# Heat stage: the first product streams rows of A in 512 columns over eight PSUM banks, and its sum is turned back

### Which function is being tuned?

```python
def _L3_gnn_ref(x, evals, evecs, t):                    # evecs is adj
    t_eff = jnp.clip(t[0], 1e-08, None)
    x_spec = jnp.einsum('nk,nc->kc', evecs, x)          # first half: A^T x
    coefs = jnp.exp(-evals * t_eff)[:, None]
    out = jnp.einsum('nk,kc->nc', evecs, coefs * x_spec)  # second half: A (coefs * x_spec)
    return out
...
x = _layernorm(x + _L3_gnn_ref(x, L3_gnn_evals, adj, L3_gnn_t), axis=-1)
```

### What does the change do?

The first half now loads 128 rows of A at a time. Each of the 32 tiles of x is the weight of eight products, whose moving data are 512 columns of the row block; each goes to a PSUM bank of its own, so that after 32 tiles the eight banks hold x_spec transposed, features on the partitions. ScalarE copies the banks to SBUF (`specT`), TensorE transposes the 32 blocks of 128 x 128 back into PSUM, and VectorE scales them by `coef` into `spec`, which now lies in the buffer of `xw`. The second half computes what it did; its first product waits for the scaled blocks four by four, and its sums go to banks 0 and 1 instead of 6 and 7.

```diff
--- before.py
+++ after.py
@@ -1478,7 +1478,7 @@
                 wgt = [sb(f"wgt2_{i}", [P, CH], c=cl) for i in range(2)]
                 rec = sb("rec", [P, 1], c=cl)
                 coef, teff = sb("coef", [P, NT], c=cl), sb("teff", [P, 1], c=cl)
-                spec = xhT
+                specT, spec = xhT, xw
                 Q = NCH
 
                 s_w, s_c, s_ta, s_fa, s_xe, s_xo, s_tr, s_ev = [sem(f"cos_{k}") for k in (
@@ -1490,6 +1490,7 @@
                 s_ln, s_x3 = sem("cos_ln_steps"), sem("cos_normed")
                 heat_in = [[sem(f"heat{half}_blk_in{i}") for i in range(RING)] for half in range(2)]
                 s_sum, s_out_of = [[sem(f"heat{half}_{k}") for half in range(2)] for k in ("summed", "read")]
+                s_spT, s_turned = sem("heat_specT"), sem("heat_spec_psum")
                 s_co, s_coef = sem("heat_exponent"), sem("heat_coef")
                 s_st4, s_ln4, s_x4, s_out = [sem(f"heat_{k}") for k in ("stats", "ln_steps", "normed", "stored")]
 
@@ -1534,7 +1535,7 @@
                                 sp.wait_ge(s_b, (NT - RING + t + 1) * Q)
                             else:
                                 sp.wait_ge(s_sum[0], t - RING + 1)
-                            sp.dma_start(blk[u][:, :], adjC[t]).then_inc(heat_in[0][u], 16)
+                            sp.dma_start(blk[u][:, :], adj[bass.ts(t, P), :]).then_inc(heat_in[0][u], 16)
                         tiles(sp, columns, RING)
 
                         def rows(t, u, r):
@@ -1603,24 +1604,39 @@
                                 weighted_sum(t, u, q)
                         cos_tiles(pe, body)
 
-                        for half, operand in enumerate((x, spec)):
-                            def product(t, u, r):
-                                pe.wait_ge(heat_in[half][u], r * 16 + 16)
-                                wait_from(pe, s_out_of[half], t - 1)
-                                first = isinstance(t, int) and t == 0
-                                for j in range(NT):
-                                    if first and half == 0 and j % 4 == 0:
-                                        pe.wait_ge(s_x3, j // 4 + 1)
-                                    if first and half == 1 and j == NT - 1:
-                                        pe.wait_ge(s_out_of[0], j + 1)
-                                    last = nc.tensor.matmul(ps[:, 6 + u % 2, 0:D], blk[u][:, j * P:(j + 1) * P],
-                                                            operand[:, j * P:(j + 1) * P], start=(j == 0),
-                                                            stop=(j == NT - 1))
-                                last.then_inc(s_sum[half], 1)
-
-                            if half == 1:
-                                pe.wait_ge(s_out_of[0], NT - 1)
-                            tiles(pe, product, RING)
+                        def project(t, u, r):
+
+                            pe.wait_ge(heat_in[0][u], r * 16 + 16)
+                            first = isinstance(t, int) and t == 0
+                            if u == 0:
+                                pe.wait_ge(s_x3, r + 1)
+                            for g in (6, 7, 0, 1, 2, 3, 4, 5):
+                                if first and g == 4:
+                                    pe.wait_ge(s_res, NT)
+                                last = nc.tensor.matmul(ps[:, g, :], x[:, bass.ts(t, P)], blk[u][:, g * 512:(g + 1) * 512],
+                                                        start=first, stop=True, skip_group_check=True)
+                            last.then_inc(s_sum[0], 1)
+                        for t in range(NT):
+                            project(t, t % RING, t // RING)
+                        for g in range(NT // 4):
+                            pe.wait_ge(s_spT, g + 1)
+                            for k in range(4):
+                                t = 4 * g + k
+                                last = nc.tensor.transpose(ps[:, g, k * P:(k + 1) * P], specT[:, t * P:(t + 1) * P],
+                                                           ident[:, :])
+                            last.then_inc(s_turned, 1)
+
+                        def product(t, u, r):
+                            pe.wait_ge(heat_in[1][u], r * 16 + 16)
+                            wait_from(pe, s_out_of[1], t - 1)
+                            first = isinstance(t, int) and t == 0
+                            for j in range(NT):
+                                if first and j % 4 == 0:
+                                    pe.wait_ge(s_out_of[0], max(j + 4, 8))
+                                last = nc.tensor.matmul(ps[:, u % 2, 0:D], blk[u][:, j * P:(j + 1) * P],
+                                                        spec[:, j * P:(j + 1) * P], start=(j == 0), stop=(j == NT - 1))
+                            last.then_inc(s_sum[1], 1)
+                        tiles(pe, product, RING)
 
                     @block.scalar
                     def _(act):
@@ -1655,6 +1671,10 @@
                                 nc.scalar.activation(expd[q % 2][:, :], tnh[q % 2][:, :], ACT.Exp,
                                                      scale=8.0).then_inc(s_r, 1)
                         cos_tiles(act, body)
+
+                        act.wait_ge(s_sum[0], NT)
+                        for g in range(NT // 4):
+                            nc.scalar.copy(specT[:, g * 512:(g + 1) * 512], ps[:, g, :]).then_inc(s_spT, 1)
 
                         def store(t, u, r):
                             act.wait_ge(s_x4, t + 1)
@@ -1750,8 +1770,8 @@
                         dve.wait_ge(s_coef, 1)
 
                         def scale(t, u):
-                            dve.wait_ge(s_sum[0], t + 1)
-                            nc.vector.tensor_scalar(spec[:, bass.ts(t, P)], ps[:, 6 + u % 2, 0:D], coef[:, bass.ds(t, 1)],
+                            dve.wait_ge(s_turned, t // 4 + 1)
+                            nc.vector.tensor_scalar(spec[:, t * P:(t + 1) * P], ps[:, t // 4, (t % 4) * P:(t % 4 + 1) * P], coef[:, bass.ds(t, 1)],
                                                     None, ALU.mult).then_inc(s_out_of[0], 1)
                         for t in range(NT):
                             scale(t, t % RING)
@@ -1765,7 +1785,7 @@
                                 dve.wait_ge(s_ln4, t * (ROOT_STEPS + 2) + step[0])
                             dve.wait_ge(s_sum[1], t + 1)
                             xt, pair = x[:, bass.ts(t, P)], moments[:, 2 * u:2 * u + 2]
-                            nc.vector.tensor_tensor(xt, xt, ps[:, 6 + u % 2, 0:D], ALU.add).then_inc(s_out_of[1], 1)
+                            nc.vector.tensor_tensor(xt, xt, ps[:, u % 2, 0:D], ALU.add).then_inc(s_out_of[1], 1)
                             dve.wait_ge(s_out_of[1], t + 1)
                             link(nc.vector.bn_stats(stats[:, 6 * u:6 * u + 6], xt))
                             link(nc.vector.bn_aggr(pair, stats[:, 6 * u:6 * u + 6]))
```

### What did one profiled run look like?

How to read it: one execution, slowest core, us unless ns; L and a number is a source line. 1 busy time by engine, 2 the same in 40 slices (tenths; PEclk the granted TensorE clock), 3 DMA queues, 4 the chain that set the end, 5 groups by cost and what they waited for, 6 DMA issues and landing times. The chain is left out here.

```text
span 2787.6 us, 56918 instructions
## 1 busy us (share of the span) xinstructions
PE 2523.4 (91%) x23725; PEld 2474.9 (89%) x23725; DVE 1651.9 (59%) x2502; ACT 1294.4 (46%) x1426; POOL 735.1 (26%) x748
## 2 busy tenths in 40 slices
PE   4899899995629999999999997859999999999999
PEld 3889879995529999999999997759999999999999
DVE  5884323323869999999999994754444442001334
ACT  4763130001248888888888883255555551000000
POOL 2552000000086676767766650000000000000000
PEclk8999989997969999999999999879999999999999
DMA  9595457762233434343434330234334436787885
GB/s 374 226 338 212 154 202 268 255 257 81 98 138 145 163 136 169 123 182 123 179 126 156 150 123 25 82 153 147 131 145 150 151 139 228 297 293 292 303 307 190
DMA packets 54512, 516.57 MB, mean 185 GB/s; under 512 B 6497, under 2 KB 16257, under 8 KB 24193
## 3 DMA queue, kind: packets, MB, share of 16 engines
q1 hardware_dynamic: 49456, 512.81, 49.1%
q10 hardware_dynamic: 4944, 2.25, 0.3%
HBM read 506.50 MB, written 8.54 MB: 185 GB/s over the span
## 5 line engine op out<-in xcount | busy, mean ns | idle before, releaser
L1132 PE MATMUL banks<-hW,wgt 128*128 128x128 f32 x6144 | 770.8, 279 | 0.0
L1132 PEld LDWEIGHTS banks<-hW,wgt 128*128 128x128 f32 x6144 | 718.2, 192 | 0.0
L1223 POOL TENSOR_SCALAR row<-row 128x1024 f32<-128x1024 f32 x128 | 462.7, 3631 | 118.2 <-POOLq L919 106.7
L1067 DVE SCALAR_TENSOR_TENSOR wgt<-banks,at 128x1024 f32<-128x1024 f32 x384 | 451.8, 1213 | 29.1 <-ACT banks L1196 28.9
L1049 DVE CUSTOM_DVE_ANT_0 score<-row,ebc 128x4096 f32<-128x4096 f32 x96 | 425.0, 4430 | 6.7 <-ACT score L1172 6.7
L1196 ACT ACTIVATE banks<-banks 128x1024 f32<-128x1024 f32 x384 | 382.0, 1007 | 100.9 <-PE banks L1122 97.2
L1172 ACT ACTIVATE score<-score,stats 128x4096 f32<-128x4096 f32 x96 | 355.6, 3704 | 26.9 <-DVE stats L1049 26.9
L1738 DVE TENSOR_TENSOR wgt<-expd,blk 128x1024 f32<-128x1024 f32 x128 | 156.8, 1225 | 261.6 <-ACT expd L1655 235.8
L1122 PE MATMUL banks<-mrow,prow 128*128 128x128 bf16 x3072 | 236.4, 220 | 28.1 <-DVE wgt L1067 27.5
L1589 PE MATMUL banks<-xw_ones,wgt 128*128 128x129 f32 x2048 | 257.3, 278 | 3.6 <-DVE wgt L1738 3.6
L1578 PE MATMUL banks<-xhT 128*128 (+1 forms) x2048 | 249.2, 275 | 0.0
(11 more groups left out here) (270 smaller groups left out, 2582.9 us busy)
## 6 DMA issues: line engine op xcount, KB each, us to landing
blk<-in_adjT_blk_dram SPq DMA_DIRECT2D x64, 2048.0 KB, 7.6
row<-in_adj_dram SPq DMA_DIRECT2D x32, 2048.0 KB, 9.3
at<-in_adjT_blk_dram SPq DMA_DIRECT2D x32, 2048.0 KB, 7.5
blk<-in_adj_cols_dram SPq DMA_DIRECT2D x32, 2048.0 KB, 7.5
ebc<-in_adjT_blk_dram SPq DMA_DIRECT2D x27, 2048.0 KB, 7.6
at_block<-in_adjT_blk_dram SPq DMA_DIRECT2D x18, 2048.0 KB, 7.7
ring_last<-in_adjT_blk_dram SPq DMA_DIRECT2D x8, 2048.0 KB, 7.6
row<-in_adjT_blk_dram SPq DMA_DIRECT2D x7, 2048.0 KB, 8.7
```

The source lines that it names most:

```text
L1067: nc.vector.scalar_tensor_tensor(out=wgt[q % WGT][:, :], in0=ps[:, 2 * (q % BANKS):2 * (q % BANKS) + 2, :] .rearrange("p a c -> p (a c)"), ...
L1132: last = nc.tensor.matmul(ps[:, 6 + u, h * D:(h + 1) * D], wgt[q % WGT][:, k * P:(k + 1) * P], hW[:, (j * HEADS + h) * D:(j * HEADS + h + ...
L1223: nc.gpsimd.tensor_scalar(piece, piece, 0.0, None, ALU.is_equal).then_inc(s_mask, 1)
```

### What were the times without the change?

| | before |
|---|---|
| time, median of 3 runs (lowest to highest) | 2787.47 us (2786.51 to 2788.43) |
| the profiled execution's own time | 2789.35 us |
| its span in the profile | 2787.6 us |
| TensorE (PE) busy, matmuls | 2523.4 us, 91% of the span |
| VectorE (DVE) busy | 1651.9 us, 59% |
| ScalarE (ACT) busy | 1294.4 us, 46% |
| matmuls of the heat stage's first half | 2048 records, 228.9 us |
| matmuls of its second half | 2048 records, 228.9 us |

### What was expected?

TensorE was taken to bound the heat stage: 9.5 us gained in the products less 6.5 us for the turn, about 3 us net, gives 2784.8 us, 8 times in 10 between 2781 and 2790 us.

### Did it help?

New time over old: 0.9984, so close to no change.

The changed kernel takes 2783.40 us (median of 19 runs, 2781.63 to 2788.76) against 2788.29 us before (median of 19 runs, 2786.08 to 2792.61) in the same sessions. The ratio is 0.9984, with a 95% interval of 0.9977 to 0.9991: faster by 0.16%, about 4.5 us, and by 2.5 us at the near end of the interval. The profiled execution took 2782.60 us, its span is 2780.8 us.

What follows compares the result with a forecast made beforehand.

Steps and rivals of the forecast that it cites:

- TensorE sets the pace: Heat stage: TensorE busy throughout both halves, 228.60 us in the first, DMA 0.79; only less TensorE time per column gains.
- The gain of the products: First half: 512 records of 512 columns at 428 ns take 219 us instead of 228.6, a gain of about 9.5 us.
- The turn: Between the halves: copies, transposes and scaling with nothing beside them; TensorE resumes after about 6 us, loss 6 to 7 us.
- VectorE's scaling as a second limit of the turn: In the turn: 32 blocks scaled at 351 ns, 11.2 us at most from about 1.7 us on; first product ends 13 to 14 us after the half.
- the forecast's shorter case: VectorE's scaling in the turn: some 9 us if the 32 scalings overlap, as eight 347 ns instructions did in 2.3 us.
- The strongest way to the other side: TensorE loses its clock in the turn; first product at half speed, 7 us more, end about 2791.5 us; no own chance given.

### Why was the prediction right, and where its steps were off?

The prediction was a gain of about 3 us to 2784.8 us, within 0.2% the likeliest; the kernel measured 2783.40 us, 4.5 us less than before by the ratio of 0.9984 (0.9977 to 0.9991). The forecast was counted from 2787.47 us, the median of three earlier runs of the kernel before; over 19 runs it measured 2788.29 us.

The main cause of the outcome: with 512 columns TensorE needs less time per column, which shortens the first half from 228.7 to 219.7 us, and the turn between the halves (bank copies, transposes, scaling), 4.8 us in which TensorE forms no products, takes half of that back. With the products cut back to 128 columns and all else kept, the half took 228.6 us again and the kernel 2795.55 us, slower than before. With the turn left out, the kernel took 2778.61 us, 9.3 us less than before: the products' gain, whole. The two sizes that the forecast had off lie on opposite sides: the gain was 0.5 us smaller than forecast, the turn 1.7 us cheaper, so the net came out 1.2 us better than the 3 us forecast, 4.2 us in the stage.

- **TensorE sets the pace, so only its time per column counts: right.** Before the change it was busy in every microsecond of both halves. After it, the second half took 228.7 us as before, and no gap came from loads.
- **The gain of the products, forecast as 9.5 us: right in size, 9.0 us measured, with a wrong reading of why.** I took the columns beyond the first 128 at 105.5 ns per 128, from the durations of a 384-column product, and the rest as a fixed cost of each record. The records follow each other by 111.7 ns at 64 columns, 111.7 at 128, 215.8 at 256 and 429.2 at 512. So up to 128 columns the pace is a floor, most likely that of the float32 weight load, and above it a record costs 0.833 ns a column and 2.5 ns. By that line 128 columns would take 109.2 ns, 2.5 ns under the floor. Leaving the floor is thus worth 2048 x 2.5 ns, 5.1 us, and paying the fixed 2.5 ns 512 times instead of 2048 times another 3.8 us; I had put all of it down to a fixed cost of about 6 ns. The practical difference: 256 columns already bring 7.7 of the 9.0 us (221.0 us for the half), which that fixed cost would have put at 6.2 us.
- The Trainium skill, "TensorE: Matmul & The Clock Gate", section "Back-to-back issue gap", gives N / 2.4 + 2.5 ns as the isolated gap of a product of N columns at the full clock, without the weight loads. With each record streaming its columns twice, as 0.833 ns a column suggests, an estimate from it is 215.8 and 429.2 ns for 256 and 512 columns, and the trace agrees to the tenth. Its section "LDWEIGHTS (loading the stationary operand)" gives P / 1.2 ns for a weight load of P columns. An estimate from it is 106.7 ns for 128 columns; the measured floor is 111.7 ns, 5 ns above it.
- **The turn, forecast as a loss of 6 to 7 us: this is the term that was mis-sized; it measured 4.8 us.** I let TensorE begin the second half 6 us after the first, with eight copies of 585 ns in a row, and the first product end 13 to 14 us after the half. The path was right: the last four transposes wait for the last copy and start 0.06 us after it ends. But the copies overlap, 4.01 us for eight and not 4.7 us, and start, waits and last transposes took 0.8 us where I had allowed 1.3 us; TensorE began after 4.8 us, and its first product ended 7.15 us later, about 12 us after the half. With only half of each bank copied, the copies took 1.7 us less but the turn shrank by just 0.6 us, because the 32 transposes, 109 ns each, then set the pace: 0.44 us a bank, close behind the copies' 0.49 us.
- **VectorE's scaling as a second limit of the turn: it was none.** The 32 scalings overlap too, 8.36 us as in the forecast's shorter case and not 11.2 us. They ended at 2551.6 us, about 1 us before the second half's first product, at 111.7 ns a record from 2546.40 us on, came to the last four blocks.
- **The strongest way to the other side, a fall of TensorE's clock in the turn: it did not come.** The granted clock stayed at 1.00 through the 4.8 us, in which TensorE was busy with transposes for 4.1 us, and the first product ran at full speed.

### What carries over to other kernels?

Where TensorE is full with float32 products of 128 moving columns, measure the distance from one record's start to the next: here it was 111.7 ns at 64 and 128 columns, about 112 ns at 6, and 215.8 ns at 256. Products of 256 columns already leave that floor; but only some 4% of such a stage is to be had (9.0 of 228.7 us with 512 columns). If the wider product needs its result turned back, price the turn as the part that nothing overlaps, by the distance between the starts of its instructions and not by their durations, and set it against the saving of the whole stage. Two engines that hand over bank by bank can lie close together (0.49 and 0.44 us a bank here), and then a faster first one gains little. Before blaming or crediting a difference of a few microseconds in a span, compare the start of the stage: here it moved by up to 5.2 us with the same code ahead of it.

### What did the runs show of the hardware that I had not expected?

A float32 product of 64 columns costs TensorE as much as one of 128: its records follow each other by 111.7 ns in both. Durations of single rows overstate a chain of like instructions: copies of 128x512 out of PSUM that last 585 to 672 ns take 4.01 us for eight, scalings of 343 ns take 8.36 us for 32, 261 ns each. Transposes of 128x128, whose weight loads last 140 ns instead of 192 ns, follow each other by 109 ns when nothing holds them up, below the 111.7 ns. Why the floor is 111.7 ns, and whether it is the load itself or the handover between load and product, no run here separates.
